# Both score banks of an attention block made in one step of 64x64 products

## The edit

The score step of group 0 emits nothing more on TensorE than the waits for its bank. The step of group 1 makes both banks: four masks as 64x64 products (a row half and a column half each), then 16 score products whose row half alternates from one to the next. One increment by 2 releases both banks. The constants have one more block of 128 columns, since the mask of a window now is read from both row halves. In ORDER the first smax (and in some blocks exp) of a block is moved behind the second score step. The order of the steps within TensorE, ScalarE, GpSimd and SyncE is the same; on VectorE the first smax moves behind one or two steps of other parts in 5 of the 16 blocks. BANKS is unchanged.

```diff
-    first = np.where(k[:, None] < WIN, np.concatenate([own, np.full_like(prev, NEG)], axis=1), right).astype(np.float32)
-    left = np.where(k[:, None] < WIN, np.concatenate([own, prev], axis=1), right).astype(np.float32)
+    first = np.concatenate([own, np.full_like(prev, NEG)], axis=1)
+    left = np.concatenate([own, prev], axis=1)
...
-        masks_h = sb("masks_h", [P, 3, P], BF16)
+        masks_h = sb("masks_h", [P, 4, P], BF16)
...
-            sp.dma_start(cst[:, 3 * P:6 * P], const[:, 3 * P:6 * P]).then_inc(s_mask_rows, 16)
+            sp.dma_start(cst[:, 3 * P:7 * P], const[:, 3 * P:7 * P]).then_inc(s_mask_rows, 16)
...
                         m, g = arg
-                        pe.wait_ge(s_masks, 1)
-                        pe.wait_ge(s_q_evac, count.after("q_evac", z, layer, m))
-                        pe.wait_ge(s_k_evac, count.after("k_evac", z, layer, m))
-                        r = DH * g
-                        mask = masks_h[:, 1 + (m > 0):2 + (m > 0), :]
-                        mm(to, ident_h[:, :], mask.to_broadcast([P, 4, P]), start=True, stop=False, skip_group_check=True)
-                        for h in range(4):
+                        if g == 1:
+                            sides = [bank("scores", z, layer, (m, 0)), to]
+                            pe.wait_ge(s_masks, 1)
+                            pe.wait_ge(s_q_evac, count.after("q_evac", z, layer, m))
+                            pe.wait_ge(s_k_evac, count.after("k_evac", z, layer, m))
                             for b in range(2):
-                                lo = m * P + WIN * b
-                                keys = kT[z][r:r + DH, h, lo:lo + P]
-                                if b == 0:
-
-                                    keys = keys.rearrange("p (a b) -> p a b", a=2)[:, ::-1, :]
-                                last = mm(to[WIN * b:WIN * (b + 1), h * P:(h + 1) * P], qT[z][r:r + DH, h, lo:lo + WIN], keys,
-                                          start=False, stop=h == 3, skip_group_check=True)
-                        last.then_inc(s_scores, 1)
+                                mask = 3 if b else 1 + (m > 0)
+                                for side in range(2):
+                                    r = DH * side
+                                    mm(sides[side][WIN * b:WIN * (b + 1), :], ident_h[r:r + WIN, r:r + WIN],
+                                       masks_h[r:r + WIN, mask:mask + 1, :].to_broadcast([WIN, 4, P]), start=True, stop=False,
+                                       skip_group_check=True)
+                            for h in range(4):
+                                for b in range(2):
+                                    lo = m * P + WIN * b
+                                    for side in range(2):
+                                        r = DH * side
+                                        keys = kT[z][r:r + DH, h, lo:lo + P]
+                                        if b == 0:
+
+                                            keys = keys.rearrange("p (a b) -> p a b", a=2)[:, ::-1, :]
+                                        last = mm(sides[side][WIN * b:WIN * (b + 1), h * P:(h + 1) * P],
+                                                  qT[z][r:r + DH, h, lo:lo + WIN], keys, start=False, stop=h == 3,
+                                                  skip_group_check=True)
+                            last.then_inc(s_scores, 2)
```

More of the change, by code:

```diff
@@ L82, in shape_constants @@
     return np.ascontiguousarray(
-        np.concatenate([ident, upto, later, causal, first, left, rows(cosines), rows(sines)], axis=1).astype(np.float32))
+        np.concatenate([ident, upto, later, causal, first, left, right, rows(cosines), rows(sines)], axis=1).astype(np.float32))
 def attention_steps(z, layer):
@@ L253, in ps @@
             return ctx.enter_context(nc.psum_tensor(name, shape, F32))
-        cst = sb("cst", [P, 6 * P])
+        cst = sb("cst", [P, 7 * P])
         ropes = sb("ropes", [P, 2, BLK, 2, DH])
@@ L540, in _ @@
             sp.dma_start(cst[:, 0:3 * P], const[:, 0:3 * P]).then_inc(s_ident, 16)
-            sp.dma_start(cst[:, 3 * P:6 * P], const[:, 3 * P:6 * P]).then_inc(s_mask_rows, 16)
+            sp.dma_start(cst[:, 3 * P:7 * P], const[:, 3 * P:7 * P]).then_inc(s_mask_rows, 16)
             load(1, 1)
             sp.dma_start(ropes[:, :, :, :, :],
-                         const[:, 6 * P:].rearrange("p (c m a f) -> p c m a f", c=2, m=BLK, a=2)).then_inc(s_ropes, 16)
+                         const[:, 7 * P:].rearrange("p (c m a f) -> p c m a f", c=2, m=BLK, a=2)).then_inc(s_ropes, 16)
             sp.dma_start(wqkv_s[:, :], wqkv[0]).then_inc(s_wqkv[0], 16)
@@ L1124, in section @@
                         v.tensor_copy(ident_h[:, :], ident)
-                        v.tensor_copy(masks_h[:, :, :], cst[:, 3 * P:6 * P].rearrange("p (k j) -> p k j", k=3)).then_inc(
+                        v.tensor_copy(masks_h[:, :, :], cst[:, 3 * P:7 * P].rearrange("p (k j) -> p k j", k=4)).then_inc(
                             s_masks, 1)
```

## What the kernel has to compute

```python
def look_around(t):
    p = jnp.pad(t, ((0, 0), (0, 0), (1, 0), (0, 0), (0, 0)))
    return jnp.concatenate([p[:, :, :w], p[:, :, 1:]], axis=3)
bk, bv = (look_around(bk), look_around(bv))
...
sim = jnp.einsum('bhwid,bhwjd->bhwij', bq, bk)
i = bt[:, :, None]
j = btk[:, None, :]
mask = (i < j) | (i > j + WINDOW) | (j == -1)
sim = jnp.where(mask, -jnp.finfo(sim.dtype).max, sim)
attn = jax.nn.softmax(sim, axis=-1)
out = jnp.einsum('bhwij,bhwjd->bhwid', attn, bv)
```

## Baseline

| | |
|---|---|
| time, median of 3 runs | 249.88 us (249.61 to 250.54) |
| profiled execution, slowest core | span 248.1 us (the 8 cores: 246.1 to 248.1) |
| TensorE busy | 220.7 us (89%) |
| VectorE busy | 183.0 us (74%) |
| ScalarE busy | 175.2 us (71%) |
| GpSimd busy | 147.4 us (59%) |
| score products (L858) | 34.9 us busy, 512 records for 256 products |
| masks of the scores (L850) | 12.2 us busy, 32 products |
| chain of waits, share by engine | TensorE 70%, VectorE 17%, ScalarE 3% |
| granted TensorE clock, mean | 0.987 |

### Profiler output for the unedited kernel

One profiled execution on the slowest core, in us unless ns is written; L12 is line 12 of the kernel. 1 busy time (PEld: TensorE's weight loads), 2 busy tenths in 40 slices (PEclk: granted clock), 3 DMA queues, 4 the chain that ended last, 5 costly groups with the idle time before them and its releaser, 6 DMA issues.

```text
span 248.1 us, 6206 instructions; the slowest of 8 cores (246.1 to 248.1 us)
## 1 busy us (share of the span) xinstructions
PE 220.7 (89%) x2082; PEld 172.1 (69%) x2082; DVE 183.0 (74%) x469; ACT 175.2 (71%) x538; POOL 147.4 (59%) x172
## 2 busy tenths in 40 slices
PE   0799889689999799999999999999999899979690
PEld 0367656267877578877788798878888598667370
DVE  6258989999998979599727767669858975834523
ACT  2076425358874899977999899969998599784120
POOL 0223565967877778899926685638735684541201
PEclk9999999999999999999999999999999999999977
DMA  5960121101010010000330000200010030100000
GB/s 144 275 205 1 37 93 42 42 3 36 11 24 0 1 44 1 3 4 16 88 91 3 0 4 0 46 3 21 4 42 4 21 87 3 40 6 3 21 0 21
DMA packets 7649, 9.25 MB, mean 37 GB/s; under 512 B 776, under 2 KB 5442, under 8 KB 7618
## 3 DMA queue, kind: packets, MB, share of 16 engines
q1 hardware_dynamic: 7460, 8.79, 13.5%
q10 hardware_dynamic: 158, 0.07, 0.1%
HBM read 4.66 MB, written 0.52 MB: 21 GB/s over the span
## 4 chain that ended last, share of the span: by engine, by line
PE 70%; DVE 17%; issue 4%; ACT 3%; POOL 2%; DMA 2%; POOLq 0%; DVEq 0%; ACTq 0%
PE shared L858 10%; PE shared L879 6%; PE shared L608 5%; PE shared L732 5%; PE shared L865 5%; PE shared L888 5%; PE shared L754 5%; PE shared L601 4%; PE shared L602 3%; PE shared L603 3%; PE shared L721 3%; PE shared L850 3%; PE shared L722 2%; PE shared L723 2%; DMA xin<-in_L_attn_x_dram 2%
## 5 line engine op out<-in xcount | busy, mean ns | idle before, releaser
L1071 ACT ACTIVATE probs<-shared,nmx 128x128 f32<-128x128 f32 x128 | 45.4, 374 | 6.6 <-DVE nmx L1334 6.1
L1415 POOL TENSOR_TENSOR rot<-rot,rs 128x512 f32<-128x512 f32 x32 | 41.0, 1283 | 10.0 <-DVE rs L1269 9.9
L1421 POOL TENSOR_TENSOR probs<-probs,rl 128x512 f32<-128x512 f32 x32 | 33.2, 1040 | 17.9 <-DVE rl L1341 17.9
L1439 POOL TENSOR_TENSOR rot<-rot,rnorm 128x512 f32<-128x512 f32 x32 | 33.2, 1043 | 9.0 <-ACT rnorm L995 8.2
L858 PE MATMUL shared<-kT,qT 64*64 64x128 f32 x512 | 34.9, 275 | 0.0
L858 PEld LDWEIGHTS shared<-kT,qT 64*64 64x64 f32 x512 | 27.2, 132 | 8.8 <-issue 8.8
L1334 DVE TENSOR_REDUCE nmx<-shared 128x4 f32<-128x512 f32 x32 | 21.9, 684 | 7.8 <-PE shared L858 5.0
L1071 ACT ACTIVATION_READ_ACCUMULATOR probs<-shared,nmx 128x1 f32 x128 | 27.2, 212 | 0.0
L608 PE MATMUL shared<-zeros_h 128*128 128x512 bf16 x69 | 20.4, 428 | 5.2 <-DVE rs L1269 1.6
L1268 DVE TENSOR_TENSOR rot<-shared,tab_c 128x512 f32<-128x512 f32 x32 | 21.8, 682 | 2.5 <-ACT sq L987 2.4
L601 PE MATMUL shared<-wqkv_hi,hT_hi 128*128 128x512 f32 x48 | 22.3, 465 | 0.6 <-DVE y L1326 0.4
(11 more groups left out here) (157 smaller groups left out, 564.0 us busy)
## 6 DMA issues: line engine op xcount, KB each, us to landing
v_even<-v_odd SPq DMA_DIRECT2D x28, 128.0 KB, 2.3
wqkv_s<-in_L_ffn_wqkv_dram SPq DMA_DIRECT2D x2, 768.0 KB, 7.5
w_s<-in_L_ffn_w_dram SPq DMA_DIRECT2D x2, 341.0 KB
xin<-in_L_attn_x_dram SPq DMA_DIRECT2D x2, 256.0 KB, 5.2
ropes<-const_dram SPq DMA_DIRECT2D x1, 512.0 KB, 7.9
wo_s<-in_L_ffn_wo_dram SPq DMA_DIRECT2D x2, 256.0 KB, 7.4
out_dram<-xnew SPq DMA_DIRECT2D x4, 128.0 KB, 1.9
cst<-const_dram SPq DMA_DIRECT2D x2, 192.0 KB, 4.2
```

The source lines that it names most:

```text
L1071: last = activation(probs[:, (n - 1) % 2, h, :], bank("scores", z, layer, arg)[:, h * P:(h + 1) * P], ACT.Exp, bias=nmx[:, (n - 1) % 2, h: ...
L1415: g.tensor_tensor(rot[:, slot, a, :], rot[:, slot, a, :], rs[:, slot, a, :], ALU.add).then_inc(s_rope_add, 1)
L1421: g.tensor_tensor(pair, pair, rl[:, (n - 1) % 2, :].unsqueeze(2).to_broadcast([P, 4, P]), ALU.mult).then_inc(s_p_norm, 1)
L1439: g.tensor_tensor(x, x, scale, ALU.mult).then_inc(s_qk_scale, 1)
```

## Measured

Slower: a run takes 10.4% more time than it did.

| | before | after |
|---|---|---|
| time, median | 250.21 us (249.61 to 250.70, 4 runs) | 276.05 us (275.46 to 277.31, 4 runs) |
| ratio, 95% interval | | 1.104 (1.100 to 1.108) |
| span of the profiled slowest core | 248.1 us | 274.1 us |
| TensorE, VectorE, ScalarE busy | 220.7, 183.0, 175.2 us | 219.9, 180.6, 175.9 us |
| score products busy | 34.9 us | 18.2 us |

The changed kernel is 26 us slower, outside the predicted range of 243.5 to 257 us.

The account below looks back on a forecast made before the run. TensorE was taken to bound the kernel from about 50 to 217 us; 6 us saved there against 7.5 to 8 us of stalls reaching the end gave about 1.7 us slower, 251.6 us, range 243.5 to 257.

Parts of the forecast that it names:

- The step on how much of the lateness reaches the end: VectorE and ScalarE waiting for each pair's first bank: 14 to 21 us of stalls, 7.5 to 8 reaching the end.
- The step on the products: On TensorE, alternating row halves shortens nothing if starts stay in order: a pair's 16 products take 1.8 to 1.9 us.
- The masks: On TensorE, four 64x64 masks side by side cost about 0.25 us where two full ones cost 0.46.
- The way to the faster side: All four parts stream together, score products halve, TensorE saves some 20 us, about 8 remain: 242 us; faster 0.38.

## Looking back

### Why the prediction was wrong

**The cause.** Each block's first score bank, which used to be made 1.6 to 4.4 us ahead of the second, is now made with it, and in sum that lateness goes through to the end nearly in full. That the place of the step is the main cause is shown from both sides: with the old products and both banks made at the place of the second, the kernel took 296.5 us, 46 more than before; with the new products and both banks at the place of the first it took 251.8 us, 24 less than the changed kernel.

The sums fit one for one. In the trace before, the starts of the two masks of a block lie apart by 41.7 us in sum over 16 blocks (51.33 and 53.15, 58.52 and 60.66, and so on to 213.14 and 215.99). With the old products at the late place the first bank is late by all of this, and the cores whose mean clock stayed at 0.947 or more took 287.7 to 289.9 us, 40 to 42 above the 247.5 or so that a core took before. With the new products a pair takes 1.4 us less on TensorE, 22 us in 16 blocks, which leaves 41.7 - 22 = 20 us of lateness; in the profiled execution of the changed kernel the six cores whose clock stayed at 0.95 or more took 263.5 to 268.4 us, 16 to 21 above. With only 11 of the 16 blocks changed, whose masks lie 23.8 us apart in sum, 23.8 - 15.4 = 8 us are left, and the cores at a clock of 0.974 or more took 254.6 to 257.9 us, 7 to 10 above.

The fit is one of sums, and block by block it does not hold. On core 4, the pair of the first block starts 1.5 us before the place where the second mask stood in the kernel before (51.08 against 52.60 us); in the fourth block it starts 5.0 us behind it, in the tenth 7.5, in the last 12.9 (228.30 against 215.43), and the core ends 16.0 us later. The lateness adds up along the kernel, but from the third block to the fourth it grows by 4.6 us, where that rule has 4.12 - 1.4 = 2.7, and from the ninth to the tenth by 0.4, where it has 3.72 - 1.4 = 2.3. The later place of the maximum in VectorE's order is part of the cause: put alone into the kernel before, it costs 5.2 us (255.4 against 250.2).

**The step on how much of the lateness reaches the end** was the one that decided the outcome, and it failed. The prediction measured how late the bank would be by when VectorE had begun its maximum (0.9 to 1.3 us a block, 14 to 21 in all) and let somewhat under half of it through, 7.5 to 8 us. It also took one pair, whose masks lie 2.16 us apart, for what most look like, where six of the 16 lie 2.8 to 4.4 us apart. What reached the end instead, on the cores with a high clock, was 40 to 42 us where TensorE saved nothing, and 16 to 21 us in the changed kernel, where the prediction had 1.7 left after the saving. The start of the reader is no measure of slack in a kernel whose engines each keep a fixed order: the reader holds up what stands behind it, ScalarE's exponentials wait (23.8 us against 6.1), the bank stays taken, TensorE stops for it, and the next block's scores start later in turn. The measure that came out right in sum was the distance between the old place and the new, less what TensorE saves on the way. By it the sum would have been 250 + 20 = 270 us before any loss of clock. In direction the prediction was right: lateness outweighed the saving, and slower had the largest chance. But both terms were far too small, 6 us for some 20 saved and 7.5 to 8 for some 40 lost, and a part of the two errors cancelled.

**The step on the products** failed as well, the other way. The prediction said that the two passes of a float32 product use one 64x64 part one after the other, so that alternating row halves would shorten nothing and 16 products would take 1.8 to 1.9 us. They take 0.87 to 0.93. With column halves alone alternating, two 64x64 parts work: two passes start every 0.11 us, and the 16 passes of eight products took 1.02 us. With row halves alternating as well, four parts work: four passes start every 0.11 us, and the 32 passes of 16 products take about the same. One pass time per product was what two parts give, and no proof that the order of the starts was the limit. The Trainium skill, TensorE: Matmul & The Clock Gate, section Part 3: Packing small matmuls — row/col tiling, says that parts of the array at different tile positions compute at the same time; the trace agrees, with the 0.87 us. TensorE saved about 1.4 us a pair instead of 0.4, and 20 us of time at the late place (296.5 to 276.1), 11 at the early one (262.7 to 251.8). Without this saving the miss would have been 46 us and not 26.

**The masks** were sized at about 0.25 us and take 0.34, too small a difference to matter.

**The way to the faster side** named in the prediction did come true in its premise: all four parts stream together and TensorE saves some 20 us. The 242 us did not follow, for want of asking where the time of the late bank would go then. Even with both banks early, 14.5 us less of TensorE's work gave 251.8 us.

**The clock** had no place in the sum, and it makes up the rest. Two things lower it. Behind stops TensorE falls to 0.50 for some microseconds, on every core. And on some cores it falls to 0.81 and stays there: on core 7 from 158.3 us on it never comes back to 1.00, while core 4 of the same execution never shows 0.81. In the profiled execution two cores with the same instructions start the score step of one block at 147.06 and 148.65 us, and that of the last block at 228.30 and 238.20 us. Between them lies this (window, us, busy, instructions, granted clock, DMA share, GB/s), first core 4, then core 7:

```profile
175.00:200.00 25.00, 21.45 (x252) 1.00 0.07 17
```

```profile
175.00:200.00 25.00, 22.58 (x206) 0.77 0.06 15
```

The metric takes the slowest core, and in all four executions the slowest core of the changed kernel had a mean clock of 0.88 to 0.89. That is some 6 to 10 us of the 26.

**Left open:** why the clock of some cores stays low over tens of microseconds; why both banks early with the new products, where TensorE works 14.5 us less, is no faster than the kernel before; and how much of the 12.6 us that both banks early with the old products lost comes from which step in between. None of these was tried by itself.

### What to carry to other kernels

Where every engine keeps a fixed order, price a moved step first by the distance it moves, over all its repetitions; when the reader happened to start says little. Here about all of that distance reached the end when score banks came late (40 to 42 us of 41.7, 16 to 21 of 20, 7 to 10 of 8, on cores with a high clock), and 12.6 us of at most 22 when the steps between them did. Merging two steps to make them cheaper moves one of them: here halving a step of 2.8 us gave 11 to 20 us at a fixed place, and the move cost 46 us. Letting the row halves and the column halves of small products alternate made them more than twice as fast, yet even with both banks early the kernel was no faster than before (251.8 us against 250.1). Whether another order of the other steps would use the saving was not tried.

### What the runs showed of the hardware

- Float32 products of 64 rows and 64 columns of weights with 128 moving columns: eight in 1.02 us when only column halves alternate, 16 in 0.87 us when row halves do too.
- Behind a stop of 4.05 us TensorE ran at a granted clock of 0.50 (1.2 GHz) for six microseconds: three products of 512 columns took 0.43 us each, where 0.23 is usual.
- In the changed kernel and in the one with 11 changed blocks, some cores, mostly in pairs (0 and 1, 2 and 3, 4 and 5, 6 and 7), hold a granted clock between the two levels of 1.2 and 2.4 GHz, while others of the same die do not (core 4 never shows 0.81 where cores 6 and 7 hold it); on core 7 it falls from 1.00 to 0.81 within a stretch in which TensorE is busy throughout:

```profile
157.00:158.00 1.00, 1.00 (x10) 1.00 0.00 0
158.00:159.00 1.00, 1.00 (x10) 0.87 0.00 0
159.00:160.00 1.00, 1.00 (x10) 0.81 0.00 0
```

  No core of the kernel before, and none with both banks early, had a mean clock under 0.96. With both banks late and the old products the mean of most cores fell to 0.92 or so, and there the profiled execution has no 0.81, only more time at 0.50. What sets the 0.81 off was not settled.
